# Expert rows read by their count from the end, with 128 filled rows ahead of each expert's

**Profiler page.** One profiled execution on the slowest core, in us unless ns is written; L12 is line 12 of the kernel. 1 busy time (PEld: TensorE's weight loads), 2 busy tenths in 40 slices (PEclk: granted clock), 3 DMA queues, 4 the chain that ended last, 5 costly groups with the idle time before them and its releaser, 6 DMA issues.

```text
span 771.0 us, 13918 instructions
## 1 busy us (share of the span) xinstructions
PE 511.3 (66%) x4004; PEld 397.9 (52%) x4004; DVE 521.0 (68%) x1425; ACT 418.1 (54%) x869; POOL 379.7 (49%) x416
## 2 busy tenths in 40 slices
PE   0335874886688898889710298898988989880000
PEld 0233552554455565556410297887888878880000
DVE  4723662776488888877446177778778787770997
ACT  5123652675467767767500287767777777770000
POOL 8510221266255555554577136776766767673000
PEclk9998787998699999999855599999999999995555
DMA  5999898899787666693123458777777777825885
GB/s 112 230 244 204 218 250 196 236 284 242 162 178 178 195 171 172 157 241 142 66 104 114 150 183 270 247 257 246 255 258 254 257 242 258 270 80 194 311 319 198
DMA packets 68880, 160.87 MB, mean 209 GB/s; under 512 B 12441, under 2 KB 32943, under 8 KB 66784
## 3 DMA queue, kind: packets, MB, share of 16 engines
q1 hardware_dynamic: 47024, 98.75, 44.0%
q0 software_dynamic: 19632, 59.43, 26.1%
q10 hardware_dynamic: 2176, 2.10, 0.8%
HBM read 90.34 MB, written 74.07 MB: 213 GB/s over the span
## 4 chain that ended last, share of the span: by engine, by line
DMA 25%; PE 23%; DVE 19%; issue 10%; SPq 8%; POOL 7%; ACT 6%; POOLq 1%; ACTq 0%; DVEq 0%
DMA y_rows<-PE_T,IDX 14%; DVE MX L738 7%; PE OX L1287 5%; PE ST L1270 5%; POOL x_rows L628 5%; PE SC L1422 4%; DMA ACC<-y_rows 4%; DVE OT L1039 4%; SPq L429 4%; DMA k_scr<-KS 3%; DMA KP<-k_scr 2%; PE SC L1252 2%; SPq L419 2%; PE ST L1434 2%; ACT WP L1172 2%
## 5 line engine op out<-in xcount | busy, mean ns | idle before, releaser
L738 DVE TENSOR_REDUCE MX<-SC 128x4 f32<-128x1024 f32 x128 | 153.7, 1214 | 91.3 <-PE SC L1252 91.1
L1103 ACT ACTIVATE PE_T<-ST 128x512 f32<-128x512 f32 x256 | 139.1, 597 | 135.9 <-PE ST L1270 135.6
L674 POOL DMA_INDIRECT y_rows<-PE_T,IDXE x128 | 147.6, 1153 | 66.0 <-DVE IDXE L979 23.0
L628 POOL DMA_INDIRECT x_rows<-XN,IDX x128 | 125.0, 976 | 89.6 <-DVE IDX L795 35.2
L1252 PE MATMUL SC<-KP,QC 32*128 32x256 f32 x512 | 61.4, 344 | 100.1 <-issue 37.0
L1422 PE MATMUL SC<-XTP,WP 128*128 128x320 f32 x768 | 124.6, 311 | 0.0
L1270 PE MATMUL ST<-QC,KP 128*128 128x256 f32 x512 | 114.2, 342 | 7.3 <-ACT PE_T L1103 5.8
L1422 PEld LDWEIGHTS SC<-XTP,WP 128*128 128x128 f32 x768 | 114.6, 190 | 0.1
L1270 PEld LDWEIGHTS ST<-QC,KP 128*128 128x128 f32 x512 | 80.3, 212 | 52.3 <-ACT PE_T L1103 27.2
L1252 PEld LDWEIGHTS SC<-KP,QC 32*128 32x128 f32 x512 | 41.1, 208 | 116.4 <-issue 82.2
L1287 PE MATMUL OX<-PE_T,V 128*32 128x256 f32 x1024 | 81.4, 443 | 0.0
(11 more groups left out here) (135 smaller groups left out, 774.0 us busy)
## 6 DMA issues: line engine op xcount, KB each, us to landing
W<-experts_dram SPq DMA_DIRECT2D x64, 384.0 KB, 4.2
x_rows<-FILL POOLq DMA_DIRECT2D x40, 576.0 KB, 8.4
XE<-x_rows SPq DMA_DIRECT2D x64, 288.0 KB, 4.9
ACC<-y_rows SPq DMA_DIRECT2D x16, 1024.0 KB, 7.3
QC<-q_scr SPq DMA_DIRECT2D x64, 128.0 KB
X<-x_rows SPq DMA_DIRECT2D x32, 144.0 KB
k_scr<-KS SPq DMA_DIRECT2D x16, 256.0 KB, 6.2
q_scr<-QS SPq DMA_DIRECT2D x16, 256.0 KB, 5.0
```

Of the source, the lines that this page charges most:

```text
L628: pool.indirect_dma_start(x_rows, bass.IndirectOffsetOnAxis(ap=IDX[:, rows, k:k + 1], axis=0), XN2[:, rows, :], None).then_inc(dispatched[ ...
L674: pool.indirect_dma_start(y_rows, bass.IndirectOffsetOnAxis(ap=IDXE[:, n % YS, j:j + 1], axis=0), Y[:, n % YS, j, :], None, bounds_check=T ...
L738: nc.vector.tensor_reduce(MX[:, u // 4].rearrange("p r (j g) -> p j r g", j=2)[:, :, :, group(u) % 4], SC[:, u % 2, :, :].rearrange("p j ( ...
L1103: nc.scalar.activation(PE_T[:, h % EXP_RING, :], ST[:, j, :], ACT.Exp, scale=SCALE).then_inc(exp_done, 1)
```

**Starting point.**

| | before |
|---|---|
| median of 3 runs | 777.93 us (776.36 to 778.4) |
| profiled execution, its own time | 772.79 us |
| its span | 771.0 us |
| PE, DVE, ACT, POOL busy | 511.3, 521.0, 418.1, 379.7 us |
| DMA, mean over the span | 209 GB/s, 160.87 MB |
| first turn's first maximum | at 27.61 us |
| last dispatch issued, landed | 426.06, 428.52 us |
| first issue of expert rows | at 428.61 us |
| last send of the experts issued | at 702.35 us |

**Computes.**

```python
def attn(q, k, v):                      # 2048 tokens in 32 blocks of 64, 8 heads along the rows
    qk = einsum('bdm,bdn->bmn', qh, kh) * scale
    return einsum('bmn,bcn->bcm', softmax(qk), vh)

def moe(x, router, gate_up, down):      # 64 experts, top 8 of each token, hidden 256, inner 128
    top_v, top_i = top_k(softmax(x @ router.T), 8)
    for e in range(64):
        y = silu(gate_e(x)) * up_e(x) @ down_e.T
        acc += comb[:, e] * y

x = x + tanh(g_xattn) * attn(layernorm(x), ctx, ctx)
x = x + tanh(g_ffn)   * moe(layernorm(x), ...)
```

**Modification.** Each expert's rows begin at row 128 of its region. Only rows 0 to 127 are filled, by 16 transfers of four experts each and one for the dummy rows, two in each of turns 0 to 4 and one in each of turns 5 to 11. No dispatch waits for a fill. SyncE reads an expert's count from the table and loads the last 128 rows, the 128 before them and the 64 before those, by three transfers at addresses worked out from the count; rows in front of the expert's first are filled ones. One row goes to one partition, where before one partition took two rows of the first 256. The fill inside the loop for experts with over 320 rows goes.

```diff
             def load_rows(i, n):
                 e = i * SLOTS + n
-                sp.dma_start(XE[:, n, 0:2, :].rearrange("p j c -> p (j c)"),
-                             x_rows[bass.ds(e * CAP, 2 * P), :].rearrange("(p j) c -> p (j c)", j=2)
-                             ).then_inc(xe_in[n], 16)
-            def load_others(i, n):
-                e = i * SLOTS + n
-                sp.dma_start(X3[:, n // 2, :], x_rows[0:DUMMY, :].rearrange("(e r) c -> e r c", r=CAP)
-                             [bass.ds(e, 2), 2 * P:MAIN, :]).then_inc(x3_in[n // 2], 16)
+                count = sp.value_load(TAB[0:1, bass.ds(e + 2 * NO, 1)], min_val=0, max_val=TOK)
+                def rows(behind, m):
+                    at = e * CAP + (count - behind) * (count > behind) if behind else e * CAP + count
+                    return x_rows[bass.ds(sp.snap(at).with_bounds(min_val=0, max_val=DUMMY - P), m), :]
+                sp.dma_start(XE[:, n, 0, :], rows(0, P)).then_inc(xe_in[n], 16)
+                sp.dma_start(XE[:, n, 1, :], rows(P, P)).then_inc(xe_in[n], 16)
+                sp.dma_start(X3[half(n), n // 2, :], rows(P + ROWS_J[2], ROWS_J[2])).then_inc(x3_in[n // 2], 16)
             for n in range(XS):
                 sp.wait_ge(dispatched[n], 16 * K8 * len(range(n, TILES, XS)))
+            sp.wait_ge(filled, 16 * FILLS)
+            sp.wait_ge(tab_dve, TAB_OPS)
             for n in range(SLOTS):
                 load_rows(0, n)
-                if n % 2 == 0:
-                    load_others(0, n)
-            sp.wait_ge(tab_dve, TAB_OPS)
...
-            nc.gpsimd.iota(IOTI[:, :], pattern=[[CAP, E]], base=1, channel_multiplier=0).then_inc(pool_const, 1)
+            nc.gpsimd.iota(IOTI[:, :], pattern=[[CAP, E]], base=1 + P, channel_multiplier=0).then_inc(pool_const, 1)
...
             def fill(n):
-                if n < 2 * E // 4:
-                    c, n = divmod(n, E // 4)
-                    return pool.dma_start(
-                        bass.AP(x_rows.tensor, (4 * n * CAP + c * P) * ROW, [[2 * ROW, P // 2], [CAP * ROW, 4], [1, 2 * ROW]]),
...
-                n -= 2 * E // 4
-                if n < E // 8:
-                    return pool.dma_start(
...
+                if n < E // 4:
+                    to = bass.AP(x_rows.tensor, 4 * n * CAP * ROW, [[2 * ROW, P // 2], [CAP * ROW, 4], [1, 2 * ROW]])
+                    of = bass.AP(FILL[:, :, :].tensor, 0, [[2 * ROW, P // 2], [0, 4], [1, 2 * ROW]])
+                    return pool.dma_start(to, of).then_inc(filled, 16)
+                return pool.dma_start(x_rows[DUMMY:DUMMY + P, :], FILL[:, 0, :]).then_inc(filled, 16)
             def fills(T, k):
-                if T.b < FILL_TURNS:
-                    first, end = (FIRST_FILLS + (FILLS - FIRST_FILLS) * t // FILL_TURNS for t in (T.b, T.b + 1))
-                    for n in range(first + k, min(first + k + 2, end)):
-                        pool.wait_ge(scored, UNITS * T.b + (n - first) + 1)
-                        fill(n)
+                n = 2 * T.b + k if T.b < TWO_FILLS else T.b + TWO_FILLS
+                if n < FILLS and (k == 0 or T.b < TWO_FILLS):
+                    pool.wait_ge(scored, UNITS * T.b + 4 * k + 1)
+                    fill(n)
...
-                        if T.b in (5, 6):
-                            pool.wait_ge(filled[T.b - 5], 16 * E // 4)
...
-            pool.wait_ge(k_in[0], 96)
-            pool.wait_ge(q_in[0], 64)
-            for n in range(FIRST_FILLS):
-                fill(n)
...
-                if T.b == 6:
-                    pool.wait_ge(filled[2], 16 * (E // 8 + 1))
```

More of the change, by code:

```diff
@@ L54 @@
 TAB_N = 2 * NO + E + 1
-FILL_TURNS = 7
 class Turn:
@@ L298, in build @@
         tab_dve = sem("tab_dve")
-        filled = [sem(f"filled{c}") for c in range(3)]
+        filled = sem("filled")
         w_in = [sem(f"w_in{n}") for n in range(SLOTS)]
@@ L318, in build @@
         o_free = sem("o_free")
-        o_fill = sem("o_fill")
         o_loaded = sem("o_loaded")
@@ L342, in hold @@
                 eng.sem_inc(own, 1)
-        FIRST_FILLS = 4
-        FILLS = 2 * E // 4 + E // 8 + 1
+        FILLS = E // 4 + 1
+        TWO_FILLS = 5
         assert SLOTS % YS == 0 and SLOTS % 4 == 0
@@ L508, in _ @@
                     load_rows(i, n)
-                    if n % 2:
-                        load_others(i, n - 1)
             for n in range(YS):
@@ L517, in _ @@
             with sp.If(over > 0):
[L519 to L522, removed]
                 with sp.Fori(0, NO) as i:
@@ L574, in fill @@
             def fill(n):
-                if n < 2 * E // 4:
-                    c, n = divmod(n, E // 4)
-                    return pool.dma_start(
-                        bass.AP(x_rows.tensor, (4 * n * CAP + c * P) * ROW, [[2 * ROW, P // 2], [CAP * ROW, 4], [1, 2 * ROW]]),
-                        bass.AP(FILL[:, :, :].tensor, c * (P // 2) * 2 * ROW, [[2 * ROW, P // 2], [0, 4], [1, 2 * ROW]])
-                        ).then_inc(filled[c], 16)
-                n -= 2 * E // 4
-                if n < E // 8:
-                    return pool.dma_start(
[L585 to L588, removed]
+                if n < E // 4:
[3 more added lines that the diff above has]
+                return pool.dma_start(x_rows[DUMMY:DUMMY + P, :], FILL[:, 0, :]).then_inc(filled, 16)
             def deviation(T, d, mv, rs, ready, per_tile, done):
@@ L653, in turn @@
                 dispatch(T, 0, 3)
-                fills(T, 2)
+                fills(T, 1)
                 dispatch(T, 3, 8)
                 keep(T)
-                fills(T, 4)
-                if T.b == 6:
-                    pool.wait_ge(filled[2], 16 * (E // 8 + 1))
             turns(turn)
@@ L922, in _ @@
             tab(nc.vector.tensor_tensor(A1[:, :], A1[:, :], A2[:, :], ALU.mult))
-            tab(nc.vector.tensor_scalar(RB[:, :], NI[:, :], CNT[:, 2:3], float(P), ALU.subtract, ALU.mult))
-            tab(nc.vector.tensor_scalar(RB[:, :], RB[:, :], EI[:, 1:2], float(MAIN - DUMMY), ALU.add, ALU.add))
+            tab(nc.vector.tensor_tensor(CNT[:, 4:5], CNT[:, 0:1], EI[:, 1:2], ALU.add))
+            tab(nc.vector.tensor_scalar(RB[:, :], NI[:, :], CNT[:, 2:3], float(-P), ALU.subtract, ALU.mult))
+            tab(nc.vector.tensor_scalar(RB[:, :], RB[:, :], CNT[:, 4:5], float(-MAIN - DUMMY), ALU.add, ALU.add))
             tab(nc.vector.tensor_tensor(TB[:, 0:NO], RB[:, :], A1[:, :], ALU.mult))
             tab(nc.vector.tensor_scalar(TB[:, NO:2 * NO], A1[:, :], EI[:, 0:1], None, ALU.mult))
-            tab(nc.vector.tensor_tensor(CNT[:, 4:5], CNT[:, 7:8], EI[:, 1:2], ALU.add))
-            tab(nc.vector.tensor_scalar(TB[:, 2 * NO:2 * NO + E], IDENT[0:E, 0:E], CNT[:, 4:5], None, ALU.mult))
+            tab(nc.vector.tensor_scalar(TB[:, 2 * NO:2 * NO + E], IDENT[0:E, 0:E], CNT[:, 0:1], None, ALU.mult))
             tab(nc.vector.tensor_copy(TB[:, 2 * NO + E:TAB_N], CNT[:, 1:2]))
@@ L973, in indices @@
                 e, s = i * SLOTS + n, n % SLOTS
-                need(dve, xe_in[s], i * 16 + 16)
-                need(dve, x3_in[s // 2], i * 16 + 16)
+                need(dve, xe_in[s], i * 32 + 32)
+                need(dve, x3_in[s // 2], i * 32 + 32)
                 if not (isinstance(i, int) and e < YS):
@@ L1400, in rows_t @@
                 e, s = i * SLOTS + n, n % SLOTS
-                need(pe, xe_in[s], (i + n // SLOTS) * 16 + 16)
+                need(pe, xe_in[s], (i + n // SLOTS) * 32 + 32)
                 if n % 2 == 0:
-                    need(pe, x3_in[s // 2], (i + n // SLOTS) * 16 + 16)
+                    need(pe, x3_in[s // 2], (i + n // SLOTS) * 32 + 32)
                 if not (isinstance(i, int) and e < 1):
```

**Estimate beforehand.** The prediction took the first stage to be bound by DMA where the change acts. It summed 777.9 - 42 (first stage) + 5 (first expert rows) + 4 (expert stage) = 745 us, with a range of 731 to 761 us.

**Effect.** The edit saved 9.4% of the run time.

The kernel after takes 702.24 us (median of 10 runs, 695.59 to 708.53), the kernel before 775.4 us on the same chips. The ratio is 0.906, with a 95% interval of 0.901 to 0.911, so the change saves about 73 us. The forecast was 745 us with a range from 731 to 761 us.

The account below looks back on a forecast made before the run.

Parts of the forecast that it names:

- The first stage is bound by DMA while fills run: First stage, turns 1 to 6: fills make DMA the bound, at share 0.90 and 25.0 us a turn.
- The saving of the first stage: First stage: with 17 fills in place of 41, turns 0 to 6 run near 18.5 us; -42 us in sum.
- The wait ahead of turn 1: VectorE's 11.66 us wait for the first scores of turn 1 should mostly go, 8 us.
- The 5 us set against it: Turns with dispatches and one fill, at 3.7 MB, give back about 5 us of the first stage's saving.
- The start of the expert stage: First rows of the expert stage: two count reads, six transfers in place of three, and address arithmetic cost +5 us.
- The expert stage, forecast as 4 us slower: Expert stage: rows come in twice the packets, half as long, and VectorE already waits for landings; +4 us allowed.
- Twice the packets at half the length: Expert stage rows: +4 us allowed; if the stage becomes bound by these packets and SyncE's count reads, 784 us.
- The expert stage bound by SyncE's count reads: Expert stage: with the packets, 0.75 us more for each of 64 experts, 48 us, 784 us; slower by over 0.3%: chance 0.05.

**Why the direction was right and the time wrong.**

The kernel became faster by two causes of which the prediction had one. The main cause is the one it named: the fills' DMA traffic in the first stage. With the old amount of fills written to a spare tensor, and no wait for them, the changed kernel took 755.05 us in place of 702.24 us: 53 of the 73 us. The other cause, about 20 us, is a side effect of reading the third block (rows 257 to 320 of an expert, which two experts share a buffer for) expert by expert, in place of one transfer for two. With that alone done, the kernel before took 753.87 us beside 776.57 us (ratio 0.975, 0.966 to 0.984). By ratios the two make 0.066 and 0.025, together 0.091, and the change made 0.094.

The forecast saved 33 us, and the profiled span became 72.0 us shorter. Of the 39 us between them the first stage has 10 us, the start of the expert stage 4.5 us, the expert stage 22.5 us and what lies behind it 2 us. So the step that put the forecast wrong is the one on the expert stage.

**The first stage is bound by DMA while fills run: right.** Turns 1 to 6 took 25.0 us at a DMA share of 0.90 and now take 17.7 us at 0.74 ((145.25 - 38.95) / 6). How the traffic reaches the chain of waits shows in SyncE's issues. The timeline of the kernel before has the six key reads of one turn with six fills, and of one without:

```profile
105.62 11.48 SPq L429 DMA_DIRECT2D KP<-k_scr  x6
...
309.53 3.96 SPq L429 DMA_DIRECT2D KP<-k_scr  x6
```

In the timeline of the changed kernel the same six, with two fills in the turn:

```profile
91.47 3.98 SPq L427 DMA_DIRECT2D KP<-k_scr  x6
```

From 75 to 115 us the granted clock of TensorE, here a mean over its two levels of 1.2 and 2.4 GHz, was 0.79 of the full one before and 0.96 after, and 0.79 again with the old amount of fills put back. TensorE had to wait for keys in between; what part of a turn's 7.3 us is the clock's wasn't separated from the traffic that made it wait.

**The saving of the first stage, forecast as 42 us: 10 us too small.** It was 55.2 us at turn 7, 55.7 us at turn 13 and 52.1 us at the last dispatch. The wait ahead of turn 1 gave 11.5 us where 8 were allowed, and turns 1 to 6 gave 43.7 us where 39 were forecast. The 5 us set against it for one fill in each of turns 5 to 11 did not come: from turn 7 to turn 13 the changed kernel needs 110.6 us and the old one, which has no fills there, 111.1 us. At 3.7 MB a turn the DMA share was 0.75, beside 0.71 in a turn without fills: the engines had room. Of the gain, 3.6 us went again behind turn 13; why wasn't looked into.

**The start of the expert stage, forecast as 5 us slower: 0.5 us slower.** The first count read and its address arithmetic did move the first load's issue from 2.5 to 3.7 us behind the last dispatch's start. But the old load of the third block, one transfer over two experts' regions, took 6.74 us in the chain of waits, and the new one for one expert 2.38 us.

**The expert stage, forecast as 4 us slower: the step that failed.** It became 18.5 us faster, 250.8 to 232.3 us. The forecast looked at the transfers that became more and shorter, and at the count reads. It didn't see that the old load of the third block had an outer count of two. That load ran on about two of the 16 DMA engines: at its tail the DMA share was 0.14 to 0.20, no more than four of its packets were ever in flight, and the count of packets of 4 B fits two that close each such load, where it fits 16 for the new ones. In the kernel before, the send of a third block landed 5.26 us after its issue where it was timed, and VectorE waited 50.6 us in all for these sends. With the third block alone read expert by expert it waited 30.4 us, and in the changed kernel 12.9 us.

The page "DMA: Bandwidth & Descriptors" of the Trainium skill states the rule, in the section "Why a DMA increments its semaphore by 16 and not by 1": a transfer runs on the largest number of engines, up to 16, that divides the size of the slowest dimension (of those that aren't of size one) in both of its access patterns. By that rule the old load runs on two engines and the new one on 16. The runs agree: reading the third block in two transfers of 64 rows cut the stretch to 234.1 us, and reading it in two transfers of half the columns, each still over two regions, left it at 254.9 us. The section also says that a transfer issued by GpSimd signals from all 16 engines; that fits a send that waits for the two slow ones, but no trace here shows the engines one by one.

What is shown, then, is that reading the third block by expert makes the stage 16.7 us shorter, and that the old load used few engines. The 1.8 us that are left of the 18.5 us are all that the count reads and the rows' new place can have won together. That other transfers land late because they queue behind the third block on those two engines is the likely link. It is argued, though one more number speaks for it: the load of an expert's first 256 rows, the same in all three kernels, landed 4.9 us after its issue in the kernel before, 3.7 us with the third block by expert and 6.0 us with it halved by columns. With the halves VectorE waited only 17.3 us for the sends, and the stage was slow all the same, because TensorE waited 27.2 us for the third block itself and SyncE's issues of weights took up to 4.48 us. So the waits for the sends are one of the ways in which such a load costs time, and not the only one. That the halves' pieces of 576 B cost something by themselves isn't ruled out.

**Twice the packets at half the length, feared as a cost and as the way to end slower: no cost to be measured.** With these loads alone put into the kernel before it took 776.89 us (ratio 1.002, 0.998 to 1.006). With the long load put back into the changed kernel it took 698.3 us, beside 702.24 us, with intervals of the two ratios that overlap.

**The expert stage bound by SyncE's count reads, feared as the way to end slower: it did become bound by SyncE's queue, at a pace that was still faster than the old one.** From about 456 to 583 us the chain of waits of the changed kernel lies in that queue. Here are its longest pieces for one expert (L444 loads weights, L483 reads the count, L489 and L491 load rows):

```profile
475.32 0.34 SPq L444
475.80 0.34 SPq L483
476.68 0.34 SPq L489
478.00 0.49 SPq L491
479.01 0.34 SPq L444
```

The forecast's price for this case was 0.75 us more for each expert. The pace became 3.6 us an expert (232.3 us by 64) where it had been 3.9 us, since the old pace had the third block's cost in it. With one issue less for each expert, by the long load, the stage took 228.6 us, and the sends were again the largest part of its chain of waits, 30% from 460 to 580 us. So the queue costs at most some 4 us now, but a gain elsewhere in the stage would meet it at once.

**What to carry to other kernels.**

Price DMA traffic that nothing waits for as if it were on the path, when the share in its stretch is near 0.9, as in the turns that took 25.0 us here; where it was near 0.7, one transfer of 576 KB more in a turn of 18 us cost nothing. For each load that a change rewrites, read the outer count of the old and of the new access pattern before bytes and packets: here 32 loads of 144 KB with an outer count of two were worth about 20 us. Its mark was a DMA share of 0.14 to 0.20 in windows of 1 us, at the period of the loop. And when a change lifts one limit, look at what sets the pace next: a cost that was feared can be real and hidden, as SyncE's count reads are here.

**What the runs showed of the hardware.**

- A load of 144 KB over two regions kept mostly one to three packets in flight, where loads with an outer count of 128 filled the 16 engines (share 0.96 and 1.02 in windows of 1 us shortly before and after such a tail). The 32 loads of this kind cost the kernel 2.5% although they carried 4.7 MB of 160.87 MB. By the packets of 4 B each was closed by two, and each load with an outer count of 64 by 16.
- SyncE's issue of a load is not of fixed length: six key reads took 3.96 us in a turn without fills and 11.48 us in one with six fills. One load of weights took SyncE 0.33 to 0.44 us in the kernel before, and up to 4.48 us with the third block read in two loads over two regions each.
- A count read, the address arithmetic and the issues of three loads took SyncE 2.6 to 2.7 us for an expert, as the starts of the first loads of neighbouring experts show:

```profile
377.72 0.35 SPq L489 DMA_DIRECT2D XE<-x_rows  x1
378.40 0.34 SPq L490 DMA_DIRECT2D XE<-x_rows  x1
379.03 0.59 SPq L491 DMA_DIRECT2D X<-x_rows  x1
380.43 0.33 SPq L489 DMA_DIRECT2D XE<-x_rows  x1
```
